# Rearranging the coefficients and the gap behind the convolution, and a row transform on eight 64x32 tiles

## What was changed

The row coefficients are kept twice instead of four times (high and low f16 part), each group of eight is transposed twice into the two halves of the partitions, in six PSUM banks ahead of the taps of the convolution's first step and two behind them, and is written out with the output channel innermost, so that a wave matmul reads 64 neighbouring elements as its weights; the two ScalarE copies that doubled the parts are gone. The low parts are taken one behind each of four results. Behind the convolution the columns are split 2, 4 and 10 around the two matmuls of the mean instead of 9, 4 and 3, four idle matmuls stand ahead of them, VectorE normalises the first five rows and a halo row, ScalarE four, and GpSimd clears the upper pads earlier and starts its first band when two gathers have been written. The row transform puts two neighbouring image rows on a partition, 64 partitions to each pair of channels, and runs on eight tiles of 64x32. The tap weights lie in one tile, scaled by one instruction.

```diff
-        g16 = u3[:, 0:4096].bitcast(f16).rearrange("p (o v k) -> p o v k", v=4, k=2 * TRUNC)
-        ft = u3[:, 0:4096].bitcast(f16).rearrange("p (o h) -> p o h", h=H)
+        g16 = u3[:, 4096:6144].bitcast(f16).rearrange("p (o v k) -> p o v k", v=2, k=2 * TRUNC)
+        ft = u3[:, 0:4096].bitcast(f16).rearrange("p (h o) -> p h o", o=C)
...
-        FT_BANKS = [0, 1, 2, 3, 0, 1, 2, 3]
+        FT_BANKS = [wide[0], wide[1], wide[2], wide[3], ps[2], ps[3], wide[0], wide[1]]
+        FT_FIRST = 6
+        DVE_ROWS = 5
+        PADS = 31
...
# SyncE: loads for the row transform (xh[3] overlaps the coefficients, and waits for ft_full as before)
-                    sp.dma_start(xh[n % 4][:, :, :], x_v[it, u, 4 * n:4 * n + 4, :, :].rearrange("c h w -> h c w")
-                                 ).then_inc(xh_in[n % 4], 16)
+                    for g in range(2):
+                        sp.dma_start(xh[n % 4][C * g:C * g + C, :, :, :],
+                                     x_v[it, u, 4 * n + 2 * g:4 * n + 2 * g + 2, :, :].rearrange("c (p v) w -> p c v w", v=2)
+                                     ).then_inc(xh_in[n % 4], 16)
...
# GpSimd, bands
-                pool.wait_ge(norm_ready, upto(it, u, 2, 2))
-                if more:
-
-                    pool.wait_ge(uu_full, upto(it, u + 1, 1, 1))
...
-                pool.memset(xn[:, :, 0:1], 0.0).then_inc(pool_step, 1)
-                pool.memset(xn[:, :, W + 1:W + 2], 0.0).then_inc(pool_step, 1)
+                pool.memset(xn[:, 0:PADS, 0:1], 0.0).then_inc(pool_step, 1)
+                pool.memset(xn[:, 0:PADS, W + 1:W + 2], 0.0).then_inc(pool_step, 1)
                 pool.memset(xn[0:C, 0:1, 1:W + 1], 0.0).then_inc(pool_step, 1)
...
+                pool.wait_ge(norm_ready, upto(it, u, 2, 2))
+                pool.wait_ge(tb_ready, upto(it, u, TB_ALL, 2))
...
# VectorE
-                dve.tensor_copy(ft[:, 8 * n:8 * n + 8, :], wide[FT_BANKS[n]].bitcast(f16).rearrange("p (o h) -> p o h", h=H)
-                                ).then_inc(ft_even, 1)
+                dve.tensor_copy(ft[:, :, 8 * n:8 * n + 8],
+                                FT_BANKS[n][:, :].bitcast(f16).rearrange("p (o h) -> p h o", h=H)).then_inc(ft_even, 1)
...
+                dve.wait_ge(norm_ready, upto(it, u, 2, 2))
+                sc, sh = sm[1][:, 6:7], sm[1][:, 8:9]
+                dve.tensor_scalar(xn[:, 1:DVE_ROWS + 1, 1:W + 1], xr[u][:, 0:DVE_ROWS, :], sc, sh, ALU.mult, ALU.add
+                                  ).then_inc(xn_top, 1)
+                dve.tensor_scalar(xn[C:P, 0, 1:W + 1], xr[u][0:C, HALF - 1, :], sc[0:C], sh[0:C], ALU.mult, ALU.add
+                                  ).then_inc(xn_top, 1)
...
# ScalarE
-                act.wait_ge(hi_done, upto(it, u, 4, 4))
-                act.copy(g16[:, :, 1, :], g16[:, :, 0, :])
-                act.wait_ge(lo_done, upto(it, u, 4, 4))
-                act.copy(g16[:, :, 3, :], g16[:, :, 2, :]).then_inc(dup_done, 1)
...
-                act.activation(xn[C:P, 0, 1:W + 1], xr[u][0:C, HALF - 1, :], ACT.Identity, bias=sh[0:C], scale=sc[0:C])
-                act.activation(xn[:, 1:BANDS[0] + 1, 1:W + 1], xr[u][:, 0:BANDS[0], :], ACT.Identity, bias=sh, scale=sc
-                               ).then_inc(xn_ready, 1)
+                act.activation(xn[:, DVE_ROWS + 1:BANDS[0] + 1, 1:W + 1], xr[u][:, DVE_ROWS:BANDS[0], :], ACT.Identity,
+                               bias=sh, scale=sc).then_inc(xn_ready, 1)
...
# TensorE
+            def keep_busy(count):
+
+                for _ in range(count):
+                    pe.matmul(wide[1][:, 0:P], ident[:, :], ident[:, :], start=True, stop=True)
+
+            def rows_dft(it, u, q):
+
+                for gq in range(4):
+                    pe.wait_ge(xh_in[gq], upto(it, u, 32 * XH_CHUNKS // 4, 32 * (q + 1)))
+                if q:
+                    pe.wait_ge(a_done, upto(it, u, 4, q))
+                pe.matmul(pw[0][0:2 * TRUNC, 0, 0:1], dft[:, :], dft[:, 0:1], start=True, stop=True)
+                for par in range(2):
+                    for gq in range(4):
+                        for g in range(2):
+                            ins = pe.matmul(pw[0][32 * gq:32 * gq + 32, g, 0:2 * W],
+                                            dft2[C * g:C * g + C, 2 * TRUNC * par:2 * TRUNC * par + 2 * TRUNC],
+                                            xh[gq][C * g:C * g + C, :, par, :], start=(par == 0), stop=(par == 1))
+                        if par:
+                            ins.then_inc(xh_read, 1)
...
                     for j in range(8):
-                        ins = pe.transpose(bank[:, P * j:P * j + P], g16[:, 8 * n + j, :, :].rearrange("p v k -> p (v k)"),
-                                           ident16[:, :])
+                        for copy in range(2):
+                            ins = pe.transpose(bank[C * copy:C * copy + C, P * j:P * j + P],
+                                               g16[:, 8 * n + j, :, :].rearrange("p v k -> p (v k)"), ident16[:, :])
...
+                coefficients(it, u, range(0, FT_FIRST))
...
+                taps_of(0)
+                coefficients(it, u, range(FT_FIRST, 8))
+
+                pe.wait_ge(ft_even, upto(it, u, 4, 3))
+                pe.wait_ge(ft_odd, upto(it, u, 4, 3))
+                taps_of(1)
+                pe.wait_ge(ft_even, upto(it, u, 4, 4))
+                pe.wait_ge(ft_odd, upto(it, u, 4, 4))
+                waves_of(0)
+                for j in range(1, CONV_STEPS):
...
-                for j in range(CONV_STEPS):
...
-                                                ft[:, :, 2 * (starts[h] + i) + par], cols[:, :],
+                                                ft[:, 2 * (starts[h] + i) + par, :], cols[:, :],
...
-                pe.wait_ge(conv_done, upto(it, u, CONV_FILLS, CONV_FILLS))
+                    keep_busy(4)
...
-                    columns_dft(it, u + 1, range(0, 9))
+                    columns_dft(it, u + 1, range(0, 2))
+                pe.wait_ge(conv_done, upto(it, u, CONV_FILLS, CONV_FILLS))
                 mean(it, u, 1, 0)
                 if more:
-                    columns_dft(it, u + 1, range(9, 13))
+                    columns_dft(it, u + 1, range(2, 6))
                 mean(it, u, 1, 1)
                 if more:
-                    columns_dft(it, u + 1, range(13, TRUNC))
+                    columns_dft(it, u + 1, range(6, TRUNC))
...
                     inverse(it, u, 1, n)
-                    if more and n >= 4:
-                        coefficients(it, u + 1, range(2 * (n - 4), 2 * (n - 4) + 2))
-
                 pe.wait_ge(in_done, upto(it, u, IN_ALL, IN_ALL))
```

More of the change, by code:

```diff
@@ L117, in constants @@
     out["dft"] = np.stack([e.real, e.imag], -1).reshape(H, 2 * TRUNC).astype(f32)
+    out["dft2"] = np.concatenate(2 * [out["dft"].reshape(C, 4 * TRUNC)], 0)
     r = np.zeros((2, K0, TRUNC, 4, 2, 4, TRUNC, 2))
@@ L142, in constants, with conv_preact_kernel @@
     lo = (base - hi.astype(np.float64)).astype(np.float16)
-    out["cols"] = np.concatenate([hi, lo, hi, lo], 0)
+    out["cols"] = np.concatenate([hi, hi, lo, lo], 0)
     return out
-def conv_preact_kernel(nc, x, p_w, q_w, cw0, cw1, w_mix, conv_b, bias, c_ident, c_ident16, c_gmean, c_fwd,
-                       c_inv, c_dft, c_taps, c_rows, c_cols, out):
+def conv_preact_kernel(nc, x, p_w, q_w, cw, w_mix, conv_b, bias, c_ident, c_ident16, c_gmean, c_fwd,
+                       c_inv, c_dft, c_dft2, c_taps, c_rows, c_cols, out):
     f32, f16 = mybir.dt.float32, mybir.dt.float16
@@ L168, in conv_preact_kernel @@
         xp = sb("xp", [P, 5 * 4 * W])
-        xh = [xp[:, 4 * W * r:4 * W * r + 4 * W].rearrange("p (c w) -> p c w", w=W) for r in (0, 1, 4)]
+        xh = [xp[:, 4 * W * r:4 * W * r + 4 * W].rearrange("p (c v w) -> p c v w", v=2, w=W) for r in (0, 1, 4)]
         px = [xp[:, 4 * W * r:4 * W * r + 4 * W] for r in (2, 3)]
@@ L190, in conv_preact_kernel @@
         yt = u3[:, :].rearrange("p (o k) -> p o k", k=PX)
-        g16 = u3[:, 0:4096].bitcast(f16).rearrange("p (o v k) -> p o v k", v=4, k=2 * TRUNC)
-        ft = u3[:, 0:4096].bitcast(f16).rearrange("p (o h) -> p o h", h=H)
-        u_t = xh[2].rearrange("p q (kx n) -> p q kx n", n=8)
+        g16 = u3[:, 4096:6144].bitcast(f16).rearrange("p (o v k) -> p o v k", v=2, k=2 * TRUNC)
+        ft = u3[:, 0:4096].bitcast(f16).rearrange("p (h o) -> p h o", o=C)
+        u_t = xp[:, 16 * W:20 * W].rearrange("p (q kx n) -> p q kx n", q=4, n=8)
         y_t = xp[:, 0:12 * W].rearrange("p (q n) -> p q n", q=4)
         z_t = px[1][:, 0:4 * C]
-        xh.append(u3[:, 4608:5120].rearrange("p (c w) -> p c w", w=W))
+        xh.append(u3[:, 4608:5120].rearrange("p (c v w) -> p c v w", v=2, w=W))
         ident, ident16 = sb("ident", [P, P]), sb("ident16", [P, P], f16)
         gmean, fwd, inv = sb("gmean", [P, P]), sb("fwd", [P, PX]), sb("inv", [P, 2 * KEPT], f16)
+        dft2 = sb("dft2", [P, 4 * TRUNC])
```

(143 more changed lines are left out.)

## What the kernel has to compute

```python
# layer 0: x = x + conv0(groupnorm(x)), with w2d[o, c, dy, dx] = conv_w[o, c, dy]
conv_out = conv2d(x, w2d, padding=1) + conv_b
x_fft = fftn(x, axes=(2, 3))[..., :16, :16]
k_fft = fftn(pad(w2d, 128 x 128))[..., :16, :16]
out = ifftn(einsum('bcxy,kcxy->bkxy', x_fft, k_fft), s=(128, 128)).real
return out + conv_out + bias
# layer 1: x = x + conv1(groupnorm(x)); 256 tiles of 10x10 pixels, step 8
X = dft2d(tiles)                              # 10x10 frequencies, complex
Y = einsum('blixy,oixy->bloxy', X, W)         # complex weights per frequency
out = idft2d(Y).real[1:9, 1:9]                # put back as 8x8 blocks
```

## Where the time went without the edit

| | |
|---|---|
| time, median of 3 runs | 2924.17 us (2921.03 to 2931.8) |
| profiled execution: time, span | 2922.95 us, 2920.8 us |
| TensorE matmul busy | 2563.4 us (88%) |
| TensorE weight load busy | 2050.9 us (70%) |
| VectorE, ScalarE, GpSimd busy | 1841.3 (63%), 1288.0 (44%), 741.6 us (25%) |
| chain that ended last | TensorE 79%, VectorE 8%, ScalarE 4% |
| mean granted TensorE clock | 0.924 |

### Its profile

One profiled execution on the slowest core, in us unless ns is written; L12 is line 12 of the kernel. 1 busy time (PEld: TensorE's weight loads), 2 busy tenths in 40 slices (PEclk: granted clock), 3 DMA queues, 4 the chain that ended last, 5 costly groups with the idle time before them and its releaser, 6 DMA issues.

```text
span 2920.8 us, 67873 instructions
## 1 busy us (share of the span) xinstructions
PE 2563.4 (88%) x24640; PEld 2050.9 (70%) x24640; DVE 1841.3 (63%) x3267; ACT 1288.0 (44%) x2177; POOL 741.6 (25%) x970
## 2 busy tenths in 40 slices
PE   1689898899988989799898998889898898998987
PEld 0468595785948768497784958668596785958776
DVE  2167575674757667476674867557575675867655
ACT  0236263462534536254462635436363362635444
POOL 3513204141131413114141131413204141131410
PEclk9789899898998999889898999989999898999998
DMA  9412605335152442605336161442704326062402
GB/s 266 101 33 70 163 19 144 73 91 142 40 145 51 130 103 70 158 19 145 77 84 150 31 170 40 125 102 57 175 13 135 87 70 163 28 168 44 110 1 59
DMA packets 284749, 281.33 MB, mean 96 GB/s; under 512 B 14948, under 2 KB 277732, under 8 KB 277988
## 3 DMA queue, kind: packets, MB, share of 16 engines
q1 hardware_dynamic: 277248, 201.38, 27.2%
q0 software_dynamic: 5408, 73.67, 9.7%
q10 hardware_dynamic: 1732, 1.54, 0.2%
HBM read 209.42 MB, written 67.11 MB: 95 GB/s over the span
## 4 chain that ended last, share of the span: by engine, by line
PE 79%; DVE 8%; issue 4%; ACT 4%; POOL 2%; DMA 1%; ACTq 1%; DVEq 0%; SPq 0%; POOLq 0%
PE pw L986 15%; PE pw L1003 13%; PE ps L933 8%; PE ps L973 8%; PE ps L1028 7%; PE ps L1055 6%; PE ps L947 4%; PE ps L939 4%; PE pw L912 2%; PE pw L855 2%; DVE s_x L597 2%; PE pw L873 2%; PE pw L898 2%; DVE s_x L578 1%; PE pw L889 1%
## 5 line engine op out<-in xcount | busy, mean ns | idle before, releaser
L986 PE MATMUL pw<-fwd,xp 100*128 100x100 f32 x4096 | 565.3, 285 | 12.2 <-DVE s_x L597 7.1
L396 POOL TENSOR_TENSOR pairs<-s_x 128x504 f32<-128x504 f32 (+1 forms) x272 | 276.1, 1015 | 1119.5 <-DMA s_x<-in_x_dram 901.5
L986 PEld LDWEIGHTS pw<-fwd,xp 100*128 100x128 f32 x4096 | 529.5, 202 | 25.3 <-ACT xp L757 11.8
L597 DVE COPY s_x<-pw 64x400 f32<-64x400 f32 x768 | 440.0, 573 | 166.7 <-PE pw L986 158.5
L757 ACT COPY xp<-ps 100x512 f32<-100x512 f32 x512 | 297.8, 585 | 322.5 <-PE ps L973 317.6
L1003 PE MATMUL pw<-wf,s_x 128*128 128x128 f32 x3200 | 410.3, 285 | 29.8 <-DVE s_x L597 29.8
L552 DVE TENSOR_TENSOR xr<-ps,xr 128x512 f32<-128x512 f32 x256 | 173.5, 683 | 375.1 <-PE ps L947 375.1
L1003 PEld LDWEIGHTS pw<-wf,s_x 128*128 128x128 f32 x3200 | 386.2, 198 | 33.1 <-ACT s_x L770 28.3
L973 PE MATMUL ps<-ident,s_x 128*100 128x128 f32 x2048 | 333.1, 291 | 73.8 <-DVE s_x L578 72.4
L785 ACT COPY u<-pw 128x512 f32<-128x512 f32 (+1 forms) x416 | 235.2, 569 | 296.0 <-PE pw L1003 296.0
L609 DVE TENSOR_TENSOR u<-ps,u 100x512 f16<-100x512 f32 x512 | 313.2, 681 | 50.4 <-ACT u L796 47.5
(11 more groups left out here) (81 smaller groups left out, 3063.0 us busy)
## 6 DMA issues: line engine op xcount, KB each, us to landing
xr<-in_x_dram SPq DMA_DIRECT2D x32, 2048.0 KB, 19.8
out_dram<-xr POOLq DMA_DIRECT2D x64, 1024.0 KB, 10.0
s_x<-in_x_dram SPq DMA_DIRECT2D x496, 128.0 KB, 2.9
xp<-in_x_dram SPq DMA_DIRECT2D x192, 256.0 KB, 3.5
u<-in_x_dram SPq DMA_DIRECT2D x64, 256.0 KB, 4.6
wf<-in_p_w_dram POOLq DMA_DIRECT2D x1, 3200.0 KB, 14.1
xr<-in_q_w_dram POOLq DMA_DIRECT2D x1, 3200.0 KB, 21.6
s_x<-in_x_dram SPq DMA_DIRECT2D x16, 96.0 KB, 2.5
```

The source lines that it names most:

```text
L396: pool.tensor_tensor(two[:, :, 1:W - 1], dst[:, :, 0:W - 2], dst[:, :, 2:W], ALU.add).then_inc(pool_step, 1)
L597: ins = dve.tensor_copy(dst, src[:, v])
L986: ins = pe.matmul(pw[(m // 2) % 2][:, m % 2, PX * j:PX * j + PX], px[m % 2][0:PX, P * j:P * j + P], fwd[0:PX, :], start=True, stop=True)
```

## Forecast, written ahead of the run

It took TensorE, busy 88% of the span, as the bound. Per image 4 (behind the convolution) + 4 (waves) + 0 (transposes) - 1 (loads) = 7 us, 16 times 112, so about 2810 us, range 2755 to 2885.

## On the chip

Run time went up by 1.2%.

The changed kernel takes 2955.12 us (median of 4 runs, 2949.98 to 2957.47), the kernel before 2922.6 us beside it: a ratio of 1.0118 with a 95% interval of 1.0079 to 1.0157. It is 1.2% slower, where 2810 us was forecast.

What follows compares the result with a forecast made beforehand.

Steps and rivals of the forecast that it cites:

- its fourth buffer is released later: In the row transform: a load buffer comes free later than before; 1 us per image was taken off for its transfers.
- Behind the convolution: After the convolution: three shorter waits (mean's matmul, normalised rows, first gather) were counted as 4 us gained per image.
- the matmul that takes the mean: Behind the convolution: with two column matmuls ahead of it instead of 18, it should give back about 1.5 us.
- The stretch of normalised rows: Behind the convolution: nine rows split over two engines, with the halo row on VectorE, should give about 0.9 us.
- The first gather: Behind the convolution: with GpSimd's band held back it should take about 0.7 us instead of 2.06, giving 1.4.
- The hope that the clock stays up: Behind the convolution: a shorter idle stretch may keep the clock up; no separate size was given.
- Waves: In the convolution: contiguous coefficients should bring 16 wave matmuls from 1.11 to about 0.6 us, 4 us over eight steps.
- Transposes: Ahead of the convolution: 128 half-width instead of 64; even or 1 us better if halves overlap, otherwise costing 3 to 4.
- Row transform: The row transform does the same arithmetic in smaller tiles; no gain or loss was counted for the arithmetic.
- The slower outcome: Non-overlapping transposes and waves, doubled row-transform quarters and a late buffer: 5 us lost net per image, 3000 us; slower 0.07.

## Review

### Why the prediction was wrong

**Main cause.** The change rebuilt how the image is loaded for the next row transform, and TensorE waits for these loads 170.2 us in the traced execution, against 26 before; the whole kernel became 33 us slower. With one issue for each load (and ScalarE's copy in the order that this gives) and the fourth load buffer in a tile that comes free early, and nothing else altered, the changed kernel took 2813.76 us instead of 2955.12; below, these are the two load edits. Those 141 us, 8.8 us an image, are the cost of the loads: TensorE's waits for them fell by 116 us, and the stretch behind the convolution, which a late row transform holds up, shrank by 1.6 us an image. The rest of the change is worth 108 us against the kernel before.

**The step that failed** is the term "its fourth buffer is released later: I take off 1 us for its transfers". It measured 8.8 us an image. The sum was 4 us (behind the convolution) + 4 (waves) + 0 (transposes) - 1 (loads) = 7 us an image. Without the load effects 108 us over 16 images are 6.8, where the other terms came to 8; by the traces they are 4.3, 3.8 and about -1. So the other terms held within about 1 us each, and the mis-sized term had two parts:

- *Doubled issues, not foreseen.* A load of four channels became two loads of 64 partitions each. The one queue issues them in turn: 0.60 us of work for each, one about every 0.8 us, against 0.37 us for a load of 128 partitions. A quarter's eight issues can only start when the previous quarter has been read. They take 6.4 to 6.9 us in one image of the trace, and 2.6 us pass from the last issue to its landing. The quarters ran every 10.4 us there, while TensorE's own work from one to the next takes 8.5 us, as measured with one issue for each load, where they do not wait. One issue for each load took 84 us off the changed kernel (2870.81 us) and ended the waits of quarters two to four (67 to 0.5 us in 15 images). The price could be read before: in the trace of the kernel before, the loads of 64 partitions for the box sums already took SyncE 599 ns each, as the last section shows. The same change makes TensorE's steps shorter (8.5 us from quarter to quarter, 9.3 before, 1039.38 to 1048.66), so less work was left to hide the loads behind; what that adds was not tested alone.
- *The late buffer, foreseen but priced too low.* The fourth buffer lies over the f16 parts. Before, their last transpose came ahead of the convolution, and the load was issued at 1012.10, just ahead of the second half of the output store (1012.42). After, it is issued from 1018.88 on, 6.35 us behind the start of that half (1012.53), and takes 10.47 us to land, where 2.6 is usual; the DMA engines' busy share is 0.97 from 1018.9 to 1024. The timelines, the kernel before and then the changed kernel:

```profile
1012.10 0.37 SPq L310 DMA_DIRECT2D u<-in_x_dram  x1
1012.42 1.13 POOL L432 DMA_DIRECT2D out_dram<-xr  x2 [7.49 <-DVE xr L619]
```

```profile
1012.53 1.13 POOL L443 DMA_DIRECT2D out_dram<-xr  x2 [2.34 <-DVE xr L637]
1018.88 3.28 SPq L314 DMA_DIRECT2D u<-in_x_dram  x2
```

With the buffer in a tile that is free early, and nothing else altered, the kernel took 2908.14 us, 47 us less. TensorE's wait ahead of the first quarter fell by 47 us too (64 to 17), and about 20 of these came back in the second quarter.

**Behind the convolution** 4 us were forecast. From the end of the statistics to TensorE's first transpose of gathered tiles the trace of before shows 8.89 us (1052.74 to 1061.63), the changed kernel 7.18 (1064.22 to 1071.40): 1.7 us gained. With both load edits it is 5.29 (1008.20 to 1013.49): 3.6 us. This image is one of the shortest of the kernel before; the means of 14 images are 9.7, 7.0 and 5.4 us, so 2.7 us were gained, and 4.3 with both load edits. The difference between the last two is the matmul that takes the mean, which stands behind two columns of the next image's column transform and so behind a late row transform. In this image its delay behind the statistics went from 1.58 to 0.05 us with both load edits (1.5 us forecast). The stretch of normalised rows, from the scale to the first gather, went from 2.02 to 1.48 us, a gain of 0.5 where 0.9 was forecast. The first gather, which ran beside GpSimd's band, went from 2.06 to 0.59 us with the band held back, as forecast. The hope that the clock stays up did not come true: behind the first transpose the granted clock is 0.50 before (1061.60 to 1065.00), 0.50 after (1071.40 to 1075.00) and 0.52 with both load edits (1013.50 to 1017.00), so nearly all at the lower level of 1.2 GHz. With both load edits it had fallen before the first transpose (0.50 from 1010.70 to 1013.50), while the trace shows TensorE at work on the columns throughout.

**Waves** were forecast to give 4 us. With 64 neighbouring elements as weights 16 matmuls of the same shape take 0.64 us instead of 1.11. Where taps follow, they start 0.48 us behind the waves' start (1055.97 to 1056.45) instead of 0.94 (1043.78 to 1044.72). The medians of all such places are 0.47 and 0.94 us, and where the row transform follows without a wait, 0.57 (both load edits) and 1.04: 0.47 us over eight steps are 3.8 us an image. The weight loads themselves take 109 ns in the mean instead of 203. The kernel before, where taps follow:

```profile
1043.78 1.11 PE L947 MATMUL ps<-cols,u 128*64 128x128 f16 x16
1044.72 1.03 PE L933 MATMUL ps<-s_x,w0s 128*64 128x512 f32 x4
```

**Transposes** were forecast even or 1 us better. The halves overlap: the first 64 half-width transposes take 1.81 us on the chain, 28 ns each, against 60 ns for a full one before. From the last group of inverse matmuls to the first taps the same image takes 11.58 us (1003.13 to 1014.71) instead of 14.16 (997.92 to 1012.08), and about 1.0 us of transposes now stands behind the taps: 1.6 us gained there. In every second image, though, this stretch grew: the means are 14.0 and 12.0 us in the images of the one kind, and 20.6 and 22.7 in those where the program's loop turns. Over all it is 17.3 and 17.4 us, so with the transposes behind the taps this term lost about 1 us an image.

**Row transform.** 32 small-tile matmuls take 1.07 us on the chain at the full clock, the eight large ones took 0.99 to 1.12 when their data was there. The forecast that the arithmetic costs the same held. With the old row transform, one issue for each load and the late buffer, the kernel took 2887.91 us, no less than the 2870.81 us of the new tiles with one issue for each load. The Trainium skill, "TensorEngine Tiling (Array Packing)", section "Key Properties", says that different tiles can load weights and multiply in parallel; the trace agrees: 32 of them, 376 ns each by the median, take 1.07 us together.

**The slower outcome** was named with a late buffer, but with the price on doubled matmuls and transposes that don't overlap. The direction came true, and that reason did not.

**Left open.** In about every second image, where the program's loop turns, TensorE stands idle for nothing that the profile names: 7.06 us ahead of the convolution before (until 1188.77), 11.60 after (until 1197.51). The six longest of these waits add up to 45.4 us before and 69.9 after, and stay at 70.3 with both load edits. What they are wasn't tried. The Trainium skill, "Runtime: NRT & Kernel Launch", section "Instruction fetch mechanics", says that a taken branch can force a fetch of instructions by DMA before execution goes on; the place at the loop's turn agrees, but no run here tests it.

### What to carry to other kernels

When a load is split for a new layout, count the issues on its queue and what gates them, not the bytes alone: here eight gated issues of 0.8 us and a landing of 2.6 us needed 9 us of work to hide behind, and the same bytes in four issues did not wait. Look for a load of the same form in the trace of before; its issue time is the price. When a tile's release moves, look what else is on the DMA engines at the new time; here a load took four times as long to land in the middle of a store. And when other steps get shorter, re-price every load that hid behind them.

### What was not expected of the hardware

SyncE's instruction for a load of half the size works longer. The instructions by line, with least, median and longest ns: in the changed kernel (64 partitions x 2 x 256 elements, 128 KB)

```profile
L314 SPq DMA_DIRECT2D xp<-in_x_dram x384: 595/599/1439, 58.8 to 2656.2; - x192
```

and with one issue for each load (128 partitions x 2 x 256, 256 KB, the same 1 KB pieces)

```profile
L313 SPq DMA_DIRECT2D xp<-in_x_dram x192: 367/373/1677, 58.6 to 2571.9; - x192
```

So halving the partitions cost 599 ns instead of 373 ns for each issue, and twice as many of them. The kernel before had both forms already: 64 partitions in the loads for the box sums (`s_x`), 128 in those for the row transform (`xp`), both in pieces of 512 bytes:

```profile
L332 SPq DMA_DIRECT2D s_x<-in_x_dram x528: 492/599/16670, 2.2 to 2734.9; - x176
L310 SPq DMA_DIRECT2D xp<-in_x_dram x192: 367/373/3894, 58.5 to 2619.2; - x192
```

The loads with 128 partitions took 373 ns with 512 byte and with 1 KB pieces, so it isn't the number of pieces; why the form with 64 partitions is slower stays open.
